# Column order of the sampling matmul, and the split of PSUM banks between the spread products and sampling

### What is the reference?

```python
# x: (32, 64, 56, 56) float32
# layer 0: convolution with weights of its own for every image
pooled = x.mean(axis=(2, 3)); h = relu(pooled @ fc1_w.T)
kern = (h @ fc2_w.T + fc2_b).reshape(B, C, 4)
cw = einsum('bct,otij->bocij', kern, cog_weight)
y = vmap(conv1)(x, sigmoid(cw) * weight[None])           # 3x3, padding 1
# layer 1: deformable convolution, then batch norm and relu
om = conv3x3(x, w_off) + b_off
dy, dx, m = om[:, :9], om[:, 9:18], sigmoid(om[:, 18:])
py = dy + row + ky;  px = dx + column + kx               # for each of the 9 taps
sampled = bilinear(x, py, px) * m                        # zero outside of the image
y = einsum('nckhw,ock->nohw', sampled, w) + b
y = relu(batch_norm(y) * gamma + beta)
# whole:
x = x + layer0(group_norm(x));  x = x + layer1(group_norm(x))
```

### Which lines change?

The sampling matmul lists its 160 columns in another order. Before, they run over lane group, channel and image row, row innermost: neighbouring columns are read 72 words apart in `z` and written next to each other in runs of 5. After, they run over lane group, image row and channel, channel innermost: they are read in runs of 8 words and written so that the 40 words of a lane group and tap lie together. VectorE reads a unit out of PSUM with a step of 8 words where it read word after word, and writes `prod` as before. The eight banks are split in another way: three for units of sampling (a unit waits for the multiplication of the one three before it) and two for the spread products (a product waits for the reading of the one two before it).

```diff
--- before.py
+++ after.py
@@ -250,8 +250,9 @@
         devy, evy, sdy, rsy, bn_scale, bn_shift0, bn_shift = (
             sb(n, [PX2, 1]) for n in ("devy", "evy", "sdy", "rsy", "bn_scale", "bn_shift0", "bn_shift"))
 
-        Cv, Ob, Zp, Db = (bank(n) for n in ("Cv", "Ob", "Zp", "Db"))
-        Vs = [bank(f"Vs{i}") for i in range(4)]
+        Cv, Ob, Zp = (bank(n) for n in ("Cv", "Ob", "Zp"))
+        Dbs = [bank(f"Db{i}") for i in range(2)]
+        Vs = [bank(f"Vs{i}") for i in range(3)]
 
         names = ("first_ld const_ld x1_st y_st x2_st om_st zeroed zeroed_p setup_v "
                  "st1_v gn1_v gn1_pe gn1_a kern_pe kern_v cw_pe sig_a gate_v dw_hi dw_lo nrm1 a_hi a_lo "
@@ -661,11 +662,11 @@
                 d = len(TAP_PAIRS) * g + j
                 if j == 0:
                     pe.wait_ge(s["oh_lo"], 2 * g + 2)
-                if d:
-                    pe.wait_ge(s["dist_a"], d)
+                if d >= 2:
+                    pe.wait_ge(s["dist_a"], d - 1)
                 for n, k in enumerate(TAP_PAIRS[j]):
                     for i in range(2):
-                        last = mm(Db[64 * i:64 * i + 64, GPX * n:GPX * n + GPX], sel[:, k, :], oh[:, g % 2, i, :],
+                        last = mm(Dbs[d % 2][64 * i:64 * i + 64, GPX * n:GPX * n + GPX], sel[:, k, :], oh[:, g % 2, i, :],
                                   start=True, stop=True)
                 last.then_inc(s["d_pe"], 1)
 
@@ -683,17 +684,17 @@
                     pe.wait_ge(s["zeroed"], 4)
                 if n == 2:
                     pe.wait_ge(s["res_v"], 2 * BANDS)
-                if n >= 4:
-                    pe.wait_ge(s["prod_v"], n - 3)
+                if n >= 3:
+                    pe.wait_ge(s["prod_v"], n - 2)
                 for k in range(TROW):
                     for j in range(QROWS):
                         r = QROWS * quad + j
                         row = z_row(q, BAND * b + r + t - 1 - 2)
-                        dst = Vs[n % 4][LANE * j:LANE * j + BLK, 0:4 * OWN * TROW * SPAN]
+                        dst = Vs[n % 3][LANE * j:LANE * j + BLK, 0:4 * OWN * TROW * SPAN]
                         m = TROW * t + k
-                        last = mm(dst.rearrange("p (g o k r) -> p g o k r", g=4, o=OWN, k=TROW)[:, :, :, k, :],
+                        last = mm(dst.rearrange("p (g k r o) -> p g k r o", g=4, k=TROW, r=SPAN)[:, :, k, :, :],
                                   xw[:, g % 2, m, BLK * r:BLK * r + BLK],
-                                  z[:, :, row:row + SPAN, OWN * m:OWN * m + OWN].rearrange("p g r o -> p g o r"),
+                                  z[:, :, row:row + SPAN, OWN * m:OWN * m + OWN],
                                   start=True, stop=True)
                 last.then_inc(s["v_pe"], 1)
 
@@ -769,7 +770,7 @@
                                    g_om[:, LPX * blk + QPX * quad:LPX * blk + QPX * quad + QPX], offsets_of(0),
                                    start=True, stop=True)
                         for k in range(TAPS):
-                            mm(Db[:, 0:2 * LPX], g_sel[:, 128 * k:128 * k + 128], g_oh, start=True, stop=True).then_inc(s["g_d"], 1)
+                            mm(Dbs[0][:, 0:2 * LPX], g_sel[:, 128 * k:128 * k + 128], g_oh, start=True, stop=True).then_inc(s["g_d"], 1)
                             pe.wait_ge(s["g_d_taken"], 1)
                             pe.sem_clear(s["g_d_taken"])
                         for quad in range(QUADS):
@@ -887,7 +888,7 @@
                 act.wait_ge(s["d_pe"], d + 1)
                 if d >= 3:
                     act.wait_ge(s["xw_a"], d - 2)
-                f(dist[:, d % 3, :, :].rearrange("p a n -> p (a n)")[:, 0:n], Db[:, 0:n], ACT.Abs).then_inc(s["dist_a"], 1)
+                f(dist[:, d % 3, :, :].rearrange("p a n -> p (a n)")[:, 0:n], Dbs[d % 2][:, 0:n], ACT.Abs).then_inc(s["dist_a"], 1)
 
             def column_tents(g, j):
                 d = len(TAP_PAIRS) * g + j
@@ -957,7 +958,7 @@
                                 f(mask[:, :].rearrange("p (a k) -> p a k", k=TAPS), turned()[:, :, 2 * TAPS:CH], ACT.Sigmoid)
                                 f(g_dy.rearrange("p (a k) -> p a k", k=TAPS), turned()[:, :, TAPS:2 * TAPS], ACT.Copy)\
                                     .then_inc(s["g_rows"], 1)
-                            f(g_dist, Db[:, 0:2 * LPX], ACT.Abs).then_inc(s["g_abs"], 1)
+                            f(g_dist, Dbs[0][:, 0:2 * LPX], ACT.Abs).then_inc(s["g_abs"], 1)
                             act.wait_ge(s["g_abs"], 1)
                             act.sem_clear(s["g_abs"])
                             f(g_xw[:, k, :], g_dist, ACT.Relu, scale=-1.0, bias=1.0).then_inc(s["g_d_taken"], 1)
@@ -1134,7 +1135,7 @@
                 m = TROW * SPAN
                 dve.wait_ge(s["v_pe"], u + 1)
                 v.tensor_tensor(prod[:, n % 2, :, m * t:m * t + m].rearrange("p (g o) m -> p g o m", g=4),
-                                Vs[u % 4][:, 0:4 * OWN * m].rearrange("p (g o m) -> p g o m", g=4, o=OWN),
+                                Vs[u % 3][:, 0:4 * OWN * m].rearrange("p (g m o) -> p g o m", g=4, o=OWN),
                                 wy[:, g % 2, 4 * quad:4 * quad + 4, TROW * t:TROW * t + TROW, :]
                                 .rearrange("p a k r -> p a (k r)").unsqueeze(2).broadcast_to([128, 4, OWN, m]),
                                 ALU.mult).then_inc(s["prod_v"], 1)
```

### Where does the old version spend its time?

How to read it: one execution, slowest core, us unless ns; L and a number is a source line. 1 busy time by engine, 2 the same in 40 slices (tenths; PEclk the granted TensorE clock), 3 DMA queues, 4 the chain that set the end, 5 groups by cost and what they waited for, 6 DMA issues and landing times.

```text
span 2274.7 us, 76944 instructions; the slowest of 8 cores (2269.0 to 2274.7 us)
## 1 busy us (share of the span) xinstructions
PE 2182.4 (96%) x32870; PEld 1111.2 (49%) x32870; DVE 1319.9 (58%) x2187; ACT 1264.1 (56%) x2168; POOL 785.4 (35%) x714
## 2 busy tenths in 40 slices
PE   4899999999999999999999999999999999999995
PEld 2445554545555455554545555454554545555452
DVE  5555655656566565655556566565656655555555
ACT  3565555556556565655655656565655656455442
POOL 6443333323333333333333333333333333332310
PEclk9899999999999999999999999999999999999997
DMA  4332322323232232322323232232322322322413
GB/s 125 80 105 67 95 69 72 97 69 94 73 95 67 78 95 72 90 75 65 93 71 96 74 92 64 78 99 68 95 73 69 92 68 67 82 76 71 109 49 96
DMA packets 145436, 185.68 MB, mean 82 GB/s; under 512 B 30908, under 2 KB 133820, under 8 KB 143040
## 3 DMA queue, kind: packets, MB, share of 16 engines
q1 hardware_dynamic: 145088, 180.68, 29.2%
HBM read 32.79 MB, written 49.60 MB: 36 GB/s over the span
## 4 chain that ended last, share of the span: by engine, by line
PE 93%; DVE 2%; ACT 1%; issue 1%; SPq 1%; DMA 1%; POOL 0%; DVEq 0%; ACTq 0%; POOLq 0%
PE Vs L694 54%; PE Cv L596 14%; PE Ob L627 8%; PE Db L668 7%; PE Zp L642 3%; PE Ob L655 3%; PE Cv L569 2%; SPq L434 1%; PE Cv L558 1%; PE Vs L596 1%; DMA z<-zs 0%; DMA xa<-in_x 0%; DVE st L998 0%; PE Zp L705 0%; DVE xa L1341 0%
## 5 line engine op out<-in xcount | busy, mean ns | idle before, releaser
L694 PE MATMUL Vs<-z,xw 128*28 128x160 f32 x16128 | 1299.3, 470 | 24.7 <-ACT xw L898 11.9
L1136 DVE TENSOR_TENSOR prod<-Vs,wy 128x480 f32<-128x480 f32 x672 | 438.6, 654 | 652.5 <-PE Vs L694 651.2
L694 PEld LDWEIGHTS Vs<-z,xw 128*28 128x28 f32 x16128 | 500.8, 120 | 557.4 <-issue 204.7
L890 ACT ACTIVATE dist<-Db 128x448 f32<-128x448 f32 (+1 forms) x560 | 282.3, 504 | 602.7 <-PE Db L668 602.0
L1148 DVE TENSOR_REDUCE yp<-prod 128x32 f32<-128x1440 f32 x224 | 370.3, 1653 | 7.8
L596 PE MATMUL Cv<-asp,dw 128*64 128x448 f16 x2520 | 339.7, 363 | 9.7 <-DVE xa L1071 4.8
L1365 POOL TENSOR_TENSOR bsp<-xn,bsp 64x896 f16<-64x896 f32 x128 | 235.7, 1842 | 308.1 <-ACT bsp L843 307.9
L898 ACT ACTIVATE xw<-dist 128x448 f32<-128x448 f32 (+1 forms) x560 | 303.2, 541 | 17.7
L1354 POOL TENSOR_TENSOR asp<-xn,asp 64x784 f16<-64x784 f32 x128 | 209.9, 1640 | 257.2 <-ACT asp L837 251.8
L1385 POOL TENSOR_TENSOR wy<-rel 128x360 f32<-128x360 f32 x112 | 88.3, 788 | 608.1 <-DVE rel L1123 323.7
L596 PEld LDWEIGHTS Cv<-asp,dw 128*64 128x64 f16 x2520 | 142.0, 110 | 192.6 <-issue 128.0
(11 more groups left out here) (142 smaller groups left out, 1606.7 us busy)
## 6 DMA issues: line engine op xcount, KB each, us to landing
z<-zs SPq DMA_DIRECT2D x512, 63.0 KB, 2.0
bwin<-bsp SPq DMA_DIRECT2D x448, 66.0 KB, 2.0
awin<-asp SPq DMA_DIRECT2D x448, 58.0 KB, 2.0
xa<-in_x SPq DMA_DIRECT2D x16, 1568.0 KB, 8.8
x<-xn SPq DMA_DIRECT2D x64, 392.0 KB, 2.7
offsets<-om SPq DMA_DIRECT2D x112, 128.0 KB, 1.7
z<-zero SPq DMA_DIRECT2D x64, 63.0 KB, 2.0
z<-zs SPq DMA_DIRECT2D x100, 36.0 KB, 1.9
```

The costliest lines, as they stand in the source:

```text
L694: last = mm(dst.rearrange("p (g o k r) -> p g o k r", g=4, o=OWN, k=TROW)[:, :, :, k, :], xw[:, g % 2, m, BLK * r:BLK * r + BLK], z[:, :, ...
L890: f(dist[:, d % 3, :, :].rearrange("p a n -> p (a n)")[:, 0:n], Db[:, 0:n], ACT.Abs).then_inc(s["dist_a"], 1)
L1136: v.tensor_tensor(prod[:, n % 2, :, m * t:m * t + m].rearrange("p (g o) m -> p g o m", g=4), Vs[u % 4][:, 0:4 * OWN * m].rearrange("p (g o ...
```

### How long did it take before?

| | |
|---|---|
| time, median of 3 runs | 2275.99 us (2275.18 to 2277.46) |
| the profiled execution | 2276.48 us, span of the slowest core 2274.7 us |
| spans of the cores | 2269.0 to 2274.7 us |
| granted TensorE clock, mean by core | 0.985 to 0.989 |
| TensorE matmul busy | 2182.4 us (96%) |
| TensorE weight load busy | 1111.2 us (49%) |
| VectorE busy | 1319.9 us (58%) |
| ScalarE busy | 1264.1 us (56%) |
| GpSimd busy | 785.4 us (35%) |
| DMA, share of 16 engines | 29.2% |
| chain that ended last | TensorE 93%, of it the sampling matmul (L694) 54% |

### What happened to the run time?

The edit saved 23.1% of the run time.

| | before | after |
|---|---|---|
| time, median | 2276.72 us (2275.18 to 2277.84, 4 runs) | 1750.34 us (1746.4 to 1754.82, 4 runs) |
| ratio, 95% interval | | 0.7689 [0.767, 0.7708] |
| span of the slowest core | 2274.7 us | 1748.6 us |
| matmul busy | 2182.4 us (96%) | 1591.3 us (91%) |
| VectorE, ScalarE busy | 1319.9, 1264.1 us | 1293.1, 1258.2 us |

What follows compares the result with a forecast made beforehand. The prediction took TensorE, chiefly the sampling matmul's streaming, to bound the kernel. It summed 2276 - 525 (matmul time saved) + 35 (new idle time) = 1786 us and said 1780 us, range 1680 to 1960 us.

Steps and rivals of the forecast that it cites:

- The bound: Steady part: TensorE bounds the kernel, busy 1881 of 1900 us, 1157 of them in the sampling matmul, whose streaming speed counts.
- The price of a column: Sampling matmul: 160 columns should take 0.138 us; the excess in 0.29 us per group is reading `z` 72 words apart.
- the loss between groups: Sampling matmul: 0.02 us lost between groups, so a group costs 0.16 us, 0.13 less, 525 us in all.
- the 600 us named as the most: Sampling matmul: upper limit on the time saved, beside the 525 us expected.
- The idle time afterwards: TensorE's steady part: VectorE's and ScalarE's chains bite, 0.3 us a step over 112 steps, 35 us.
- The banks: PSUM banks: the new split removes little, as TensorE hardly waits for Db.
- VectorE's read: VectorE's read with a step of 8 words should cost about the same.
- The other side: Sampling matmul: four float32 streams share a path, no gain; lost bank adds 0.4 us a step, 2320 us; slower: 0.04.
- the penalty only half removed: Sampling matmul's read of `z`: an in-between case, near 2000 us; no chance of its own given.

### Why was the prediction right?

**The main cause.** The kernel is 526 us faster because the sampling matmul now reads its columns from SBUF in runs of 8 words; it used to read each 72 words from the last. Its busy time fell from 1299.3 to 701.6 us. With the new order but a scattered write (neighbouring columns 15 words apart in PSUM) the kernel took 1760.41 us, ratio 0.7707; with the scattered read but a write in runs of 40 words it took 2283.1 us, where the kernel before took 2285.27 on the same chip. So the whole excess lay on the read side, in a matmul of float32 with four column groups side by side.

**The bound.** The prediction said that TensorE bounds the kernel and that the streaming of the sampling matmul is what counts. Right: the matmul time fell by 591 us, the idle time took 65 back, and 526 us remain.

**The price of a column.** The prediction took 0.055 us for 64 float32 columns from a small matmul, so 0.138 us for 160, and called the rest of the 0.29 us that a group of four matmuls took before the price of the read 72 words apart. Right: such a group now takes 0.142 us. The scattered read alone restores 470 ns per instruction. Reading every fourth word restores it too (2287.04 us, 470 ns), and reading pairs of words removes nearly all of it (1779.25 us, 316 ns). So it is not distance that costs, it is that each word is taken singly, with no neighbour beside it. How near the neighbour has to be is open: next to it is enough, four words off is not, and a step of two words was not tried. The Trainium skill states a rule for this on the page "SBUF — State Buffer", section "Door 1: The DMA port swizzle (why `[64,N]` ≈ `[32,N]`)": a line is 16 bytes, and two hits in a line are needed for full bandwidth. The measured 0.29, 0.155 and 0.142 us for single words, pairs and runs of eight agree with it, but for 7% of the excess that remain with pairs. The same note names 4 float32 values as how far one can stride for free; here a step of four words cost the full 0.29 us.

**The term that was mis-sized: the loss between groups.** The prediction added 0.02 us a group for what is lost between groups, and so came to 525 us of matmul time. The trace has 0.142 us a group beside 0.138 without any loss, so 0.004 us is lost. Over the 4032 groups the 0.016 us too many make 65 us, and another 24 us come from rounding the gain of 0.136 us a group down to 0.13. The pace inside a unit, 0.294 - 0.142 = 0.152 us a group, would have given 613 us; the busy time of the sampling matmul fell by 597.7 us, and units at the lower clock (1.82 us where 1.02 is usual) are part of the difference. That is close to the 600 us named as the most, and the error of the term is 73 us.

**The idle time afterwards.** The prediction allowed 35 us of new idle time, and named two chains: ScalarE's distance and tent (the making of the column weights), and VectorE's 1.65 us sum with only three banks. The growth was 65.0 us, and the cause named was wrong, which is the step of the prediction that failed: waits for ScalarE's column weights before the sampling matmul stayed at 12 us, and the weight loads that waited for VectorE's product fell from 51.2 to 33.8 us. The waits of the weight loads, before (us in total, times, longest):

```profile
PEld Vs L694 <- DVE prod L1136: 51.2, 152, 0.4
```

The same after:

```profile
PEld Vs L695 <- DVE prod L1137: 33.8, 109, 0.4
```

What grew is the wait for the projected rows that a DMA brings into `z`. The profile names that transfer for 34.8 us after (7.7 before) and calls 34.1 us "issue" (5.1 before); of these 34.1, 30.3 us ended 0.09 us after such a transfer had landed, in front of a step's first unit, as all 5.1 before did. So the rows of `z` account for 12.8 us before and 65.1 after, 52.3 of the 65.0 us of growth. The prediction had no term for them. One long case is shown to its end: the sync engine's queue issued the four transfers of a group of rows from 1632.97 us on, the last at 1635.93 us, which landed 2.00 us later, the unit that needed it began at 1638.18 us after 3.78 us without a matmul, and since the granted clock had fallen to 0.50 (1.2 GHz) by then, that unit and the next took 1.82 us each where 1.02 is usual. The Trainium skill, "TensorE: Matmul & The Clock Gate", section "What's actually happening", names two states of this clock, 1.2 GHz and 2.4 GHz; the 0.50 and 1.00 of the rows agree. Why the transfers arrive late was not tried: in 25 of these 33 waits the last transfer landed within 2.3 us of its issue, so it was issued late, in one it took 2.9 us and in seven 4.7 to 9.2 us.

**The two errors cancel in part.** Matmul time fell by 591.1 us (597.7 in sampling, 6.6 given back elsewhere) where 525 were put down, and idle time grew by 65.0 where 35 were: 66 less 30 is the 36 us between the summed 1786 us and the measured 1750.34. That the forecast of 1780 us lies within 2% of the measurement is in part luck: both terms were too small, with opposite signs.

**The banks.** The prediction said that the new split of banks removes little. Right: with only the banks changed the ratio of times was 1.0008 [0.9985, 1.0031], and with the old banks and the new order it was 0.7659 [0.7608, 0.771] beside 0.7689 [0.767, 0.7708] of the whole change. The intervals leave room for a difference of about a per cent at the new pace. Before the change the spread matmul had waited 0.6 us in all for ScalarE to read its one bank, so there was little to win.

**VectorE's read.** The prediction said that a step of 8 words in PSUM costs VectorE about the same. Right: the multiplication took 654 ns before and 650 after.

**The other side.** The prediction's rival was that four float32 streams share a limit, which would have kept 0.29 us per group, for some 2320 us with the waits it added for the lost bank. The four streams now have 0.142 us, so no such limit lies at 0.29. Nor was the penalty only half removed, which it put near 2000 us.

### What carries over to other kernels?

Compare a matmul's time per column with another matmul of the same type in the same trace: here 0.29 us for 160 columns (1.8 ns each) beside 0.055 us for 64 contiguous ones in a small neighbour (0.9 ns each) showed a factor of two that no busy share shows (TensorE stood at 96% either way). If the moving operand is float32 and its words are taken singly, four or more words apart, reorder the columns so that at least two neighbours are read together (0.155 us a group here), better eight (0.142 us), even at the price of a scattered write or of a strided read on the engine that empties PSUM. When a step becomes a quarter shorter, look next at the transfers that feed it: here the waits for them grew from 12.8 to 65.1 us, and after one of 3.78 us the clock was at its lower level. Do not stop at the name "issue" in a profile: set the start of the waiting instruction beside the landing times of the transfers it needs.

### What did the runs show of the hardware that was not expected?

- A matmul's write to PSUM was not slowed by a step of 15 words: 310 ns mean and 1.02 us a unit, the same as with runs of 40 words (308 ns, 1.02 us). The Trainium skill, "PSUM — Partial Sum Buffer", section "Specifications (TRN2)", says that any access pattern that isn't contiguous slows matmuls significantly; for this float32 matmul with 28 output partitions per column group the measurement says otherwise.
- The read penalty is as large at 16 bytes as at 288 bytes: 470 ns in both, 1304.4 and 1299.3 us busy.
- Four float32 streams in four column groups keep the pace of one: 0.142 us per group of 160 columns, where a single stream's pace from the small matmul gives 0.055 x 160 / 64 = 0.138 us.
- After 3.78 us without a matmul the granted clock was 0.50 in the stretch from 1638.00 to 1643.00 us, in which TensorE was busy for 4.82 us, and 0.99 in the stretch from 1643.50 us.
